# An attention kernel's first unit takes its keys in two parts, the first part's sums scaled and added on PE

## The chip, the cores and the metric

The kernel runs on one core of a Trainium2 chip. The metric is the device time of one execution in microseconds (us); the time given is the median of several runs. Its engines are called PE (matrix products), DVE (vector), ACT (scalar, exponentials), POOL (general) and SP (issues transfers).

## What is computed

Two transformer layers over 2048 rows of 128 values: a first attention-like block and a mixture of experts, then causal softmax attention with 16 heads of 8 dimensions, then a second mixture of experts with a capacity. The change touches the attention alone:

```python
q, k, v = (proj(Wq, bq), proj(Wk, bk), proj(Wv, bv))      # 16 heads, DK = 8
scores = jnp.einsum('bhqd,bhkd->bhqk', q, k) / np.sqrt(DK)
scores = jnp.where(causal[None, None], scores, -1000000000.0)
attn = jax.nn.softmax(scores, axis=-1)
out = jnp.einsum('bhqk,bhkd->bhqd', attn, v)
```

## The kernel before

Attention is worked in 16 units, `UNITS` (line 1186): a unit is `(i, g)`, four heads (group `i`, 0 to 3) and one block `g` of 512 queries, and the blocks go from the last, 3, to the first, so that the longest units come first. A unit `(i, g)` sees the keys of blocks 0 to `g`.

Each unit has two passes. The first finds the maximum of every query's row: PE makes scores with queries on the partitions into one of two double banks `max_ps` (line 1460, `chunk`), and DVE reduces the bank (lines 1633 to 1647). Such a piece is a chunk; `CHUNKS` (line 1203) lists them, 30 for a unit of block 3: 24 full ones of 1024 columns (4 rows of 128 queries, 3 key blocks, 2 pairs of heads), the narrower rests of the diagonal block, and 2 for the diagonal itself. PE may be two chunks ahead of DVE. After a unit's last chunk DVE reduces to `neg_max` (line 1653), POOL splits it into three bf16 parts (`split_max`, line 1737, four instructions, `parts_ready`), PE turns these parts inside a later chunk, the fourth of the next unit (`TURN_DELAY = 3`, `TURNS`, lines 1485 to 1487), DVE copies the turned rows out (line 1631), SP stores them to DRAM (line 1391) and reads them back into three rows of `qop` (line 1397), so that the second pass's products come out with the maximum subtracted.

The second pass goes by steps of 128 keys (`STEPS`, line 1194; 15 for a unit of block 3). In a step PE makes four banks of scores with keys on the partitions (line 1527), ACT takes the exponential (line 1716), and PE adds the products with V and a column of ones into `o_ps` (line 1548). When a unit is done, ACT copies `o_ps` to `o_sb` (`copy_sums`, line 1708), behind the first step of the next unit; SP stores it (line 1404), and at the end of the stage the sums are divided, turned and added to the rows (`finish`, and lines 1660 to 1698), for block 0 directly with `turn_unit`.

PE works in order. Which chunks, products and scores follow one another on it is written out ahead by a planner, `interleave` (line 1231), which walks through the stage with assumed durations: a chunk of 1024 columns costs DVE 1.22 us, a step's products on PE 0.59 for each half, the way of a maximum through DRAM 6.0 (`round_trip`). It returns `slots` (how many chunks and product halves go before each pair of scores), the order of SP's transfers and the places of the `finish` parts. For the first scores PE fills the last ten chunks ahead of them with two empty products each (`keep_busy`, line 1592).

POOL's program in this stage is: wait for the last parts of Q and K in DRAM, issue the 54 loads of the operands of head groups 1 to 3 (`load_rows`, line 1735), then `split_max` for each unit in turn.

Of the kernel before, what the change touches and what calls it, by code (L numbers as in the profile page):

```python
# [18 lines left out]
ALU = mybir.AluOpType  # L19
# [1166 lines left out]
UNITS = [(i, g) for g in reversed(range(NB)) for i in range(NQ)]  # L1186
NU = len(UNITS)
TURN_DELAY = 3
HALVES = 2
# [5 lines left out]
for _u, (_i, _g) in enumerate(UNITS):  # L1195
    STEPS += [(_u, "full", _kt, 0) for _kt in range(4 * _g)] + [(_u, "diag", 4 * _g, 0)]
    STEPS += [(_u, "pack", 4 * _g, 0), (_u, "rest", 4 * _g + 1, 256)]
# [6 lines left out]
for _u, (_i, _g) in enumerate(UNITS):  # L1204
    _own = []
    for _r in range(4):
        _own += [(_u, "full", _r, (_p,), _c, TB) for _c in range(_g) for _p in range(2)]
        if _r:
            _own += [(_u, "rest", _r, _pairs, _g, 128 * _r) for _pairs in (((0, 1),) if _r < 3 else ((0,), (1,)))]
    _own += [(_u, "diag", 0, (_p,), _g, TB) for _p in range(2)]  # L1210
    if _u:
# [3 lines left out]
        TURNS[len(CHUNKS) + TURN_DELAY] = _u - 1  # L1215
    CHUNKS += _own
# [14 lines left out]
def interleave():  # L1231
# [7 lines left out]
    for s, x in enumerate(STEPS):  # L1239
        act_work += [(True, QUAD * s + j) for j in range(QUAD)]  # L1240
        if s in FIRST_STEP and x[0]:
            act_work.append((False, x[0] - 1))
# [3 lines left out]
    while n <= NCH or m < 2 * NS or h < HALVES * NS:  # L1246
# [48 lines left out]
        elif pick == "chunk":  # L1295
# [6 lines left out]
            taken[n] = dve  # L1302
            if n in LAST_CHUNK:
# [4 lines left out]
        elif pick == "scores":  # L1308
            pe += (TB - STEPS[m // 2][3]) * 0.42e-3 + 0.01 + (mask if STEPS[m // 2][1] == "diag" else 0.0)
            given[m] = pe + tail  # L1310
            if n > NCH and len(late) < 3 * (NB - 1) and copied[NQ * (len(late) // 3 + 1) - 1] is not None:
                if len(late) % 3 == 0:
                    begun = max(dve, copied[NQ * (len(late) // 3 + 1) - 1] + 8.0)
# [7 lines left out]
        else:  # L1321
            pe += (TB - STEPS[h // HALVES][3]) / HALVES * 1.9e-3 + move
# [14 lines left out]
def stage_attention(nc, S, A):  # L1337


    with ExitStack() as ctx:  # L1340
# [17 lines left out]
        unit_inv = sb("unit_inv", [128, 4, QUAD])  # L1358
        unit_out = sb("unit_out", [128, 4, QUAD, DK])
# [23 lines left out]

        slots, dma_order, late = interleave()

        @block.sync
        def _(sp):
            def max_rows(u):
# [4 lines left out]
                sp.wait_ge(max_stored, 16 * (u + 1))  # L1393
                if u >= ROWS_AHEAD:
# [11 lines left out]
            def sums(u):  # L1406
                g = UNITS[u][1]
                sp.wait_ge(o_out[0], 64 * (u // 2 + 1))
# [4 lines left out]
            for kind, u in dma_order:  # L1413
                if kind == 0:
                    max_rows(u)
                elif UNITS[u][1]:
# [3 lines left out]
                    if u == 0:  # L1420
# [9 lines left out]
        def _(pe):  # L1430
# [29 lines left out]
            def chunk(n):  # L1460
# [7 lines left out]
                if n - 2 in TURNS:  # L1468
                    pe.wait_ge(turn_done, TURNS[n - 2] + 1)
                bank = max_ps[n % 2]  # L1470
# [7 lines left out]
                else:  # L1478
                    for k, p in enumerate(pairs):
                        for a in range(2):  # L1480
                            last = pe.matmul(bank[:, a, k * width:(k + 1) * width], S.qop[rows(a), 2 * i + p, blk(4 * g + r, 128)],  # L1481
                                             S.kop[rows(a), 2 * i + p, TB * c:TB * c + width], start=(k == 0),
                                             stop=(k == len(pairs) - 1 and (a == 1 or n not in TURNS)))
                if n in TURNS:
                    pe.wait_ge(parts_ready, TURNS[n] + 1)
                    last = turn(TURNS[n], False)
                last.then_inc(scores_ready, 1)
# [769 lines left out]
```

## Time and profile before

| | us |
|---|---|
| median of 3 runs | 836.23 |
| lowest and highest run | 831.66, 840.22 |
| the profiled execution | 835.55 |
| its span | 833.7 |

The span runs from the first to the last instruction that the profile shows; the execution's own time is a little longer. Busy time counts work alone: registers, branches, semaphores and waits are not in it. Lines such as L1716 are lines of the kernel's source. In a timeline, a row stands for one instruction or for several of a kind in a row (x4), with start and duration; what is in brackets is how long the engine stood idle before it, and what released it. All times are counted from the span's start.

### The profile page before, as it was taken

To read this page: it belongs to the slowest core of one execution; us is meant where nothing else is said; L and a number is where in the kernel's file an instruction comes from. 1 tells how busy PE (TensorE), PEld (TensorE's weight loads), DVE (VectorE), ACT (ScalarE), POOL (GpSimd) and SP (SyncE) were. 2 spreads that over 40 slices of the span, in tenths; PEclk is the share of its full clock that TensorE was granted. 3 is DMA by queue.
4 is the path that set the end of the run, shared out by engine and by line. 5 is a ranking of instruction groups with operands and counts; after the bars stand their busy time and mean duration, and the time that the engine had idled before them with its cause. 6 is when DMAs were issued, how large, how long until landed. Compare 5 with 4: busy or idle time off the path is not lost. (4 is left out here: it accounts for less than half of the span.)

```text
span 833.7 us, 16789 instructions
## 1 busy us (share of the span) xinstructions
PE 669.5 (80%) x6419; PEld 339.1 (41%) x6419; DVE 581.3 (70%) x1127; ACT 423.1 (51%) x870; POOL 254.5 (31%) x327
## 2 busy tenths in 40 slices
PE   3867899888557578999999999999997863548994
PEld 2435569777434011323222333333333440125763
DVE  5686664333393997989899999999985438872441
ACT  2442324444226007888979999998886530001220
POOL 2491436777545930000000000000011000026866
PEclk9885899999869568999999999999999885667998
DMA  6001415555333980000000100001000214001632
GB/s 194 0 1 50 150 41 136 162 166 153 102 105 122 126 95 1 3 8 7 2 6 3 32 6 6 3 7 33 8 13 6 77 51 151 2 7 47 141 60 24
DMA packets 31904, 48.10 MB, mean 58 GB/s; under 512 B 8305, under 2 KB 14897, under 8 KB 31826
## 3 DMA queue, kind: packets, MB, share of 16 engines
q1 hardware_dynamic: 22258, 33.52, 13.2%
q0 software_dynamic: 8992, 12.47, 9.2%
q8 instruction: 52, 0.85, 0.4%
q10 hardware_dynamic: 576, 1.05, 0.3%
q14 instruction: 26, 0.21, 0.1%
HBM read 35.77 MB, written 11.30 MB: 56 GB/s over the span
## 5 line engine op out<-in xcount | busy, mean ns | idle before, releaser
L1716 ACT ACTIVATE probs<-st 128x512 f32<-128x512 f32 (+1 forms) x576 | 298.1, 572 | 103.9 <-PE st L1527 77.3
L1642 DVE TENSOR_REDUCE chunk_max<-max 128x2 f32<-128x1024 f32 x192 | 223.6, 1216 | 17.2 <-PE max L1481 15.9
L1548 PE MATMUL o_acc<-probs,v_all 128*9 128x256 f32 (+1 forms) x2688 | 174.3, 351 | 6.0 <-ACT xc_s L1708 3.8
L1481 PE MATMUL max<-kop,qop 48*128 48x512 bf16 (+3 forms) x576 | 102.4, 372 | 21.8 <-DVE chunk_max L1642 18.3
L1745 POOL CAST max_parts<-neg_max 128x16 bf16<-128x16 f32 x16 | 3.2, 203 | 306.7 <-DVE neg_max L1653 306.7
L1527 PE MATMUL st<-qop,kop 51*128 51x512 bf16 (+1 forms) x448 | 85.7, 379 | 7.8 <-ACT probs L1716 4.8
L1548 PEld LDWEIGHTS o_acc<-probs,v_all 128*9 128x9 f32 x2688 | 47.3, 90 | 90.0 <-issue 46.7
L1938 ACT ACTIVATE act_g<-g_ps 128x320 f32<-128x320 f32 x32 | 14.0, 437 | 114.5 <-PE u_ps L1898 114.5
L1527 PEld LDWEIGHTS st<-qop,kop 51*128 51x128 bf16 x448 | 21.7, 93 | 89.8 <-ACT probs L1716 82.2
L1481 PEld LDWEIGHTS max<-kop,qop 48*128 48x128 bf16 x576 | 27.4, 95 | 66.5 <-DVE chunk_max L1642 41.1
L818 PE MATMUL hid<-x_slots,w 128*128 128x128 f32 x312 | 43.1, 281 | 13.7 <-issue 13.5
L962 POOL DMA_INDIRECT x_rows<-h_rows,from_row x39 | 39.5, 1014 | 32.8 <-DVE to_row L915 21.2
L818 PEld LDWEIGHTS hid<-x_slots,w 128*128 128x128 f32 x312 | 37.8, 191 | 18.6 <-issue 18.2
L967 POOL DMA_INDIRECT y_two<-y_rows,to_row x39 | 38.4, 985 | 17.2 <-issue 9.8
L2073 POOL DMA_INDIRECT out<-y_rows,to_row x24 | 36.8, 1532 | 18.9 <-DVE y_rows L2034 11.5
L865 ACT ACTIVATE sd_s<-hid,w 128x128 f32<-128x128 f32 x80 | 22.8, 367 | 38.4 <-PE hid L818 38.4
L2025 DVE TENSOR_TENSOR gated<-act_g,u_ps 128x320 f32<-128x320 f32 x32 | 15.6, 488 | 38.0 <-ACT act_g L1938 38.0
L1639 DVE TENSOR_REDUCE chunk_max<-max 128x8 f32<-128x1024 f32 x32 | 38.7, 1223 | 4.1 <-PE max L1450 3.3
L2063 POOL DMA_INDIRECT x_rows<-h_rows,from_row x24 | 23.7, 988 | 54.0 <-DVE to_row L2009 47.0
L1644 DVE TENSOR_REDUCE chunk_max<-max 128x2 f32<-128x768 f32 x32 | 29.8, 950 | 4.7 <-PE max L1481 4.6
L865 ACT ACTIVATE hid_sb<-hid,w 128x128 f32<-128x128 f32 x76 | 21.7, 368 | 22.2 <-PE hid L818 22.2
L1646 DVE TENSOR_REDUCE chunk_max<-max 128x4 f32<-128x512 f32 (+1 forms) x32 | 30.2, 943 | 1.0 <-PE max L1481 1.0
(327 smaller groups left out, 1064.8 us busy)
## 6 DMA issues: line engine op xcount, KB each, us to landing
w<-in_wx SPq DMA_DIRECT2D x39, 258.0 KB
qk_parts<-parts_sb SPq DMA_DIRECT2D x8, 384.0 KB, 2.5
w_all<-in_wx SPq DMA_DIRECT2D x8, 320.0 KB, 4.7
qop<-qk_parts POOLq DMA_DIRECT2D x36, 64.0 KB, 7.6
h_rows<-hn SPq DMA_DIRECT2D x8, 256.0 KB, 2.3
wgt<-in_wg SPq DMA_DIRECT2D x8, 256.0 KB
wup<-in_wu SPq DMA_DIRECT2D x8, 256.0 KB
wdn<-in_wd SPq DMA_DIRECT2D x8, 256.0 KB
```

The lines of the kernel that those rows point to most:

```text
L818: pe.matmul(hid_ps[f][:, 0:XW], w1[t % XB][:, blk(f, 128)], x_slots[:, t % 3, :], start=True, stop=True).then_inc(hid_ready, 1)
L865: act.activation(hid[FC * p + f][:, 0:XW], hid_ps[f][:, 0:XW], ACT.Gelu, bias=w1[t % XB][:, F + f:F + f + 1]).then_inc(gelu_done, 1)
L962: pool.indirect_dma_start(x_rows[:, t % XG, :], None, A["h_rows0"], bass.IndirectOffsetOnAxis(M.from_row[:, t:t + 1], 0)).then_inc(x_in[t ...
L967: pool.indirect_dma_start(A["y_two0"], bass.IndirectOffsetOnAxis(M.to_row[:, t:t + 1], 0), y_rows[:, t % 3, :], None).then_inc(y_out[t % 3 ...
L1481: last = pe.matmul(bank[:, a, k * width:(k + 1) * width], S.qop[rows(a), 2 * i + p, blk(4 * g + r, 128)], S.kop[rows(a), 2 * i + p, TB * c ...
L1527: pe.matmul(banks[a][:, off:TB], S.kop[rows_max(a), 2 * i + p, blk(kt, 128)], S.qop[rows_max(a), 2 * i + p, TB * g + off:TB * (g + 1)], st ...
L1548: last = pe.matmul(o_ps[32 * j:32 * j + VW, start:stop], S.v_all[:, tile, QUAD * i + j, :], probs[:, s % NPROBS, j, start - back:stop - ba ...
L1639: dve.tensor_reduce(own[:, :, 1, p, :].rearrange("q r a -> q a r"), bank[:, :, :].rearrange("q a (r w) -> q a r w", r=4), AX.X, ALU.max).t ...
L1642: dve.tensor_reduce(own[:, r, 2 + c, p, :], bank[:, :, :], AX.X, ALU.max).then_inc(chunk_done, 1)
L1646: dve.tensor_reduce(own[:, r, 0, :, :].rearrange("q p a -> q a p"), bank[:, :, 0:2 * width].rearrange("q a (p w) -> q a p w", p=2), AX.X, ...
L1716: act.activation(probs[:, s % NPROBS, j, off:TB], st_ps[n % 3][:, off:TB], ACT.Exp, scale=DK ** -0.5).then_inc(st_free, 1)
L2073: pool.indirect_dma_start(A["out"], bass.IndirectOffsetOnAxis(M.to_row[0:n, ST * e + c:ST * e + c + 1], 0), y_rows[0:n, e % 3, c, :], None ...
```

## The change

The first unit, `(0, 3)`, becomes two entries of `UNITS`, each with its own range of key blocks in `KEYS`: unit 0 takes blocks 0 and 1 (16 full chunks, 8 steps), unit 1 block 2 and the diagonal block 3 (14 chunks, 7 steps). There are 17 units; the chunks and steps are in number what they were. Unit 0's maximum is that of its own keys; unit 1's reduction goes over the chunk maxima of both parts, so it is the row's full maximum. Unit 0's sums are copied out by ACT right after its own last step, are turned by PE into free columns of the bank of a later chunk (`FADE_CHUNK`: chunk 43, the fourteenth of unit 2), are multiplied by DVE with `fade`, and are added by PE into the accumulator of unit 1 with 16 products ahead of its last step. `fade` is the exponential of the difference of the two maxima: POOL subtracts, ACT takes the exponential behind unit 1's first step. Both parts use the same rows of `qop`, so SP reads unit 1's maximum in only when all 32 exponentials of unit 0 are done. The planner gets the new order of the copies and small costs for the two additions on PE and DVE.

```diff
-UNITS = [(i, g) for g in reversed(range(NB)) for i in range(NQ)]
+UNITS = [(0, NB - 1)] + [(i, g) for g in reversed(range(NB)) for i in range(NQ)]
+KEYS = [(0, 2, False), (2, NB - 1, True)] + [(0, g, True) for i, g in UNITS[2:]]
...
 TURN_DELAY = 3
+FADE_DELAY = 13
...
 for _u, (_i, _g) in enumerate(UNITS):
-    STEPS += [(_u, "full", _kt, 0) for _kt in range(4 * _g)] + [(_u, "diag", 4 * _g, 0)]
-    STEPS += [(_u, "pack", 4 * _g, 0), (_u, "rest", 4 * _g + 1, 256)]
+    _first, _end, _diag = KEYS[_u]
+    STEPS += [(_u, "full", _kt, 0) for _kt in range(4 * _first, 4 * _end)]
+    if _diag:
+        STEPS += [(_u, "diag", 4 * _g, 0), (_u, "pack", 4 * _g, 0), (_u, "rest", 4 * _g + 1, 256)]
...
     _own = []
+    _first, _end, _diag = KEYS[_u]
     for _r in range(4):
-        _own += [(_u, "full", _r, (_p,), _c, TB) for _c in range(_g) for _p in range(2)]
-        if _r:
+        _own += [(_u, "full", _r, (_p,), _c, TB) for _c in range(_first, _end) for _p in range(2)]
+        if _r and _diag:
             _own += [(_u, "rest", _r, _pairs, _g, 128 * _r) for _pairs in (((0, 1),) if _r < 3 else ((0,), (1,)))]
-    _own += [(_u, "diag", 0, (_p,), _g, TB) for _p in range(2)]
+    if _diag:
+        _own += [(_u, "diag", 0, (_p,), _g, TB) for _p in range(2)]
+    if _u == 2:
+        _wide = [c for c in _own if c[2] == 3 and c[1] == "rest"][0]
+        _own.remove(_wide)
+        _own.insert(FADE_DELAY, _wide)
...
         TURNS[len(CHUNKS) + TURN_DELAY] = _u - 1
+    if _u == 2:
+        FADE_CHUNK = len(CHUNKS) + _own.index(_wide)
...
         act_work += [(True, QUAD * s + j) for j in range(QUAD)]
-        if s in FIRST_STEP and x[0]:
-            act_work.append((False, x[0] - 1))
+        if s == LAST_STEP[0] or (s in FIRST_STEP and x[0] > 1):
+            act_work.append((False, max(x[0] - 1, 0)))
...
             taken[n] = dve
+            if n == FADE_CHUNK:
+                pe, dve, taken[n] = pe + 0.5, dve + 0.4, dve + 0.4
...
             given[m] = pe + tail
-            if n > NCH and len(late) < 3 * (NB - 1) and copied[NQ * (len(late) // 3 + 1) - 1] is not None:
+            if n > NCH and len(late) < 3 * (NB - 1) and copied[NQ * (len(late) // 3 + 1)] is not None:
                 if len(late) % 3 == 0:
-                    begun = max(dve, copied[NQ * (len(late) // 3 + 1) - 1] + 8.0)
+                    begun = max(dve, copied[NQ * (len(late) // 3 + 1)] + 8.0)
...
         else:
-            pe += (TB - STEPS[h // HALVES][3]) / HALVES * 1.9e-3 + move
+            pe += (TB - STEPS[h // HALVES][3]) / HALVES * 1.9e-3 + move + (1.2 if h == HALVES * LAST_STEP[1] else 0.0)
...
         unit_inv = sb("unit_inv", [128, 4, QUAD])
+        fade = sb("fade", [128, 4, QUAD])
+        faded = sb("faded", [128, 4, QUAD, VW])
...
+        def early_sums(t):
+            return max_ps[FADE_CHUNK % 2][:, t // 2, 384 + 36 * (t % 2):420 + 36 * (t % 2)]
+
...
                 sp.wait_ge(max_stored, 16 * (u + 1))
+                if u == 1:
+                    sp.wait_ge(st_free, QUAD * FIRST_STEP[1])
...
                 g = UNITS[u][1]
-                sp.wait_ge(o_out[0], 64 * (u // 2 + 1))
+                sp.wait_ge(o_out[0], 64 * (u // 2))
...
                     max_rows(u)
-                elif UNITS[u][1]:
+                elif u and UNITS[u][1]:
...
                         sums(u)
-                    if u == 0:
+                    if u == 1:
...
                     pe.wait_ge(turn_done, TURNS[n - 2] + 1)
+                if n - 2 == FADE_CHUNK:
+                    pe.wait_ge(divided, 1)
...
                                              S.kop[rows(a), 2 * i + p, TB * c:TB * c + width], start=(k == 0),
-                                             stop=(k == len(pairs) - 1 and (a == 1 or n not in TURNS)))
+                                             stop=(k == len(pairs) - 1 and (a == 1 or n not in TURNS) and n != FADE_CHUNK))
...
                     last = turn(TURNS[n], False)
+                if n == FADE_CHUNK:
+                    pe.wait_ge(o_free, 1)
+                    for t in range(4):
+                        last = pe.matmul(early_sums(t), o_sb[:, 0, blk(t, 128)], S.ident.rearrange("p (j c) -> p j c", c=32)[:, :, 0:VW],
+                                         start=False, stop=(t % 2 == 1))
...
                     pe.wait_ge(st_free, QUAD * (s + 1))
+                if h == HALVES * LAST_STEP[1]:
+                    pe.wait_ge(divided, 1)
+                    for t in range(4):
+                        for j in range(QUAD):
+                            pe.matmul(o_ps[32 * j:32 * j + VW, blk(t, 128)], faded[:, t, j, :], S.ident, start=False, stop=False)
...
                 elif part == 0:
-                    pe.wait_ge(divided, NB - g)
+                    pe.wait_ge(divided, NB + 1 - g)
...
                     take_turn(TURNS[n])
-                bank, p, own = max_ps[n % 2], pairs[0], chunk_max[:, u % 2, :, :, :, :]
+                if n == FADE_CHUNK:
+                    dve.wait_ge(o_zeroed, 5)
+                    for t in range(4):
+                        last = dve.tensor_tensor(faded[:, t, :, :], early_sums(t).rearrange("p (j c) -> p j c", c=VW),
+                                                 fade[:, t, :].unsqueeze(2).to_broadcast([128, QUAD, VW]), ALU.mult)
+                    last.then_inc(divided, 1)
+                bank, p, own = max_ps[n % 2], pairs[0], chunk_max[:, max(u, 1) % 2, :, :, :, :]
...
                     if u >= 2:
-                        dve.wait_ge(parts_ready, u - 1)
+                        dve.wait_ge(parts_ready, max(u - 1, 2))
+                    first, end = (2 + KEYS[0][0], 2 + KEYS[0][1]) if u == 0 else (0, g + 2)
                     dve.tensor_reduce(neg_max[:, u % 2, :, :, :].rearrange("q r p a -> q r (p a)"),
-                                      chunk_max[:, u % 2, :, 0:g + 2, :, :].rearrange("q r c p a -> q r (p a) c"), AX.X, ALU.max,
+                                      own[:, :, first:end, :, :].rearrange("q r c p a -> q r (p a) c"), AX.X, ALU.max,
...
                     act.wait_ge(unit_turned, u - NU + 3)
-                elif u >= 2:
-                    act.wait_ge(o_out[u % 2], 64 * (u // 2))
+                elif u == 2:
+                    act.wait_ge(scores_ready, FADE_CHUNK + 1)
+                elif u > 2:
+                    act.wait_ge(o_out[u % 2], 64 * (u // 2 - (u + 1) % 2))
...
                     act.activation(probs[:, s % NPROBS, j, off:TB], st_ps[n % 3][:, off:TB], ACT.Exp, scale=DK ** -0.5).then_inc(st_free, 1)
-                if s == FIRST_STEP[u] and u:
+                if s == LAST_STEP[0]:
+                    copy_sums(0)
+                if s == FIRST_STEP[1]:
+                    act.wait_ge(parts_ready, 2)
+                    act.activation(fade[:, :, :], fade[:, :, :], ACT.Exp, scale=DK ** -0.5).then_inc(o_zeroed, 1)
+                if s == FIRST_STEP[u] and u > 1:
...
                 pool.wait_ge(neg_max_ready, u + 1)
+                if u == 1:
+                    pool.tensor_tensor(fade[:, :, :], neg_max[:, 1, :, :, :].rearrange("q r p a -> q r (p a)"),
+                                       neg_max[:, 0, :, :, :].rearrange("q r p a -> q r (p a)"), ALU.subtract)
...
     A["qk_parts"] = nc.dram_tensor("qk_parts", (2, 3, DK, H, NT), BF16, kind="Internal").ap()
-    A["max_rows"] = nc.dram_tensor("max_rows", (NQ * NB, 2, 3, 2, TB), BF16, kind="Internal").ap()
+    A["max_rows"] = nc.dram_tensor("max_rows", (NU, 2, 3, 2, TB), BF16, kind="Internal").ap()
```

## Rows read from the trace of the kernel before

**Rows 1.** The page's slices (40 of 20.8 us), busy tenths.
```profile
PE   3867899888557578999999999999997863548994
...
DVE  5686664333393997989899999999985438872441
ACT  2442324444226007888979999998886530001220
```

**Rows 2.** Busy time by stretch; its first line names the columns.
```profile
core 0: us, PE busy (x) PEld busy (x) DVE busy (x) ACT busy (x) POOL busy (x), PEclk, DMA share, GB/s
269.08:302.60 33.52, 18.06 (x86) 4.13 (x84) 33.14 (x30) 0.00 (x0) 28.87 (x53) 0.54 0.99 120
314.56:355.70 41.14, 38.19 (x443) 10.75 (x443) 35.07 (x33) 33.64 (x64) 0.85 (x4) 0.92 0.01 2
...
340.00:600.00 260.00, 248.79 (x3355) 80.70 (x3349) 240.57 (x237) 228.18 (x441) 9.82 (x46) 0.98 0.04 10
622.30:688.00 65.70, 50.07 (x699) 27.48 (x698) 30.64 (x75) 35.82 (x76) 5.07 (x8) 0.87 0.14 44
```

**Rows 3.** DVE's timeline: start us, us, instruction, count, idle before and its releaser.
```profile
269.08 13.66 DVE L1642 TENSOR_REDUCE chunk_max<-max 128x2 f32<-128x1024 f32 x12 [0.65 <-PE max L1481]
...
302.64 0.30 DVE L1653 TENSOR_REDUCE neg_max<-chunk_max 128x16 f32<-128x80 f32 x1
...
306.46 0.28 DVE L1631 CAST max_turned<-max 48x128 bf16<-48x128 f32 x1
306.67 0.67 DVE L1646 TENSOR_REDUCE chunk_max<-max 128x4 f32<-128x512 f32 x1
307.27 6.86 DVE L1642 TENSOR_REDUCE chunk_max<-max 128x2 f32<-128x1024 f32 x6
315.20 2.42 DVE L1642 TENSOR_REDUCE chunk_max<-max 128x2 f32<-128x1024 f32 x2 [1.08 <-PE max L1481]
```

**Rows 4.** POOL's timeline, its first and last load and the first split.
```profile
268.20 3.49 POOL L1735 DMA_DIRECT2D qop<-qk_parts  x6 [4.44 <-POOLq L999]
...
296.31 1.64 POOL L1735 DMA_DIRECT2D kop<-qk_parts  x3
303.01 0.20 POOL L1745 CAST max_parts<-neg_max 128x16 bf16<-128x16 f32 x1 [5.06 <-DVE neg_max L1653]
...
303.86 0.22 POOL L1751 TENSOR_TENSOR max_parts<-max_rest,max_parts 128x16 bf16<-128x16 f32 x1
```

**Rows 5.** Timeline of SP and PE around the first scores.
```profile
306.77 0.32 SPq L1391 DMA_DIRECT2D max_rows<-max_turned  x1
...
311.49 1.68 SPq L1397 DMA_DIRECT2D qop<-max_rows  x2
...
314.56 0.39 PE L1527 MATMUL st<-qop,kop 51*128 51x512 bf16 x2 [1.71 <-DMA qop<-max_rows]
```

**Rows 6.** Landing of SP's stores (line 1391); DMA share after the first one.
```profile
DMA to landing us min/median/max: 1.4/1.4/4.7
...
309.00:309.50 0.50, 0.46 (x2) 0.00 (x0) 0.50 (x1) 0.00 (x0) 0.00 (x0) 1.00 0.15 9
```

**Rows 7.** Timeline, from the second unit's turn to the third's.
```profile
346.37 0.27 DVE L1631 CAST max_turned<-max 48x128 bf16<-48x128 f32 x1
...
348.09 1.44 SPq L1397 DMA_DIRECT2D qop<-max_rows  x2
...
352.85 0.38 PE L1527 MATMUL st<-qop,kop 51*128 51x512 bf16 x2
...
384.69 0.28 DVE L1631 CAST max_turned<-max 48x128 bf16<-48x128 f32 x1
```

**Rows 8.** Timeline of PE and ACT in the tail: operations of the kinds added.
```profile
672.67 0.62 PE L1548 MATMUL o_acc<-probs,v_all 128*9 128x128 f32 x16
677.71 1.08 PE L1559 MATMUL max<-consts_s,xc_s 128*128 128x36 f32 x8 [0.72 <-ACT xc_s L1708]
...
677.06 0.60 ACT L1708 ACTIVATE xc_s<-o_acc 128x512 f32<-128x512 f32 x1 [0.75 <-PE o_acc L1548]
```

## The prediction, made before the change was run

> **What bounds the kernel now.** The page's slices come first [rows 1]. From slice 17 to slice 30 (a slice is 20.8 us) PE shows 9, DVE 8 or 9 and ACT 7 to 9: this is the attention stage, and three engines work in lockstep in it. In slices 14 and 15 ACT shows 0 while DVE shows 9: the first unit's scan for its maximum, with nothing for ACT to do, while transfers load the other units' operands.
>
> The busy time by stretch gives the sizes [rows 2]. From 314.56, when the first scores are made, to 355.70 PE is busy 38.19 of 41.14 us, DVE 35.07, ACT 33.64. From 340 to 600 it is PE 248.79 of 260, DVE 240.57, ACT 228.18. So PE is the fullest (96%) and DVE close behind. Over the first scan, 269.08 to 302.60, it is DVE that has no gap: 33.14 of 33.52, while PE idles nearly half of it and ACT all.
>
> The DVE timeline shows the scan itself [rows 3]: 12 full chunks of keys in 13.66 us, 1.14 each; the unit's maximum at 302.64; three chunks of the next unit; the turned maximum copied at 306.46; the first waits for PE from 315.20 on. POOL's timeline [rows 4] is the view that decides here. POOL issues 54 loads of operands back to back, from 268.20 to 297.95 (the last group starts at 296.31 and takes 1.64), and only then stands idle 5.06 us for the maximum. Its split of the maximum, four instructions, takes 303.01 to 304.08: 1.07 us.
>
> SP stores the turned maximum at 306.77, reads it back into qop from 311.49, and PE makes the first scores at 314.56 [rows 5]: 8.1 us after the turned copy. The store's landing took 4.7 us here against a median of 1.4, and the DMA engines, full over the whole scan (share 0.99), were empty only by 309.5 [rows 2, 6]. Later the same round trip has no such neighbour: turn at 346.37, read issued at 348.09 for 1.44 us [rows 7]. With 3.07 us from issue to scores, as at 311.49 to 314.56 [rows 5], that is 4.8 us from the turn.
>
> **The change part by part.** Unit 0 becomes two: key blocks 0 and 1 (16 full chunks, 8 steps), and block 2 with the diagonal (14 chunks, 7 steps). The 30 chunks and 15 steps are the same work; what moves is when the first maximum is known. I compare one landmark, the moment at which unit (1, 3), the second group of heads, makes its first scores: 352.85 now [rows 7], chunk 67 being just taken. It starts with about the same chunks behind it in both kernels, since its maximum is still turned in chunk 63 and what is left of the stage after it is the same work. PE being 96% busy behind it, a delay there has nothing to vanish in, and I carry it to the end at full price.
>
> Step 1, the maximum. 16 chunks from 269.08 at 1.14 are 18.2 us, the reduction 0.30 [rows 3]: 287.6. That is 15.0 earlier than 302.6.
>
> Step 2, POOL. The loads are not moved, and the split of unit 0 stands behind them on POOL. It starts at 298.0, not 287.6, and ends 1.07 later, at 299.1. Of 15.0 us, 5.0 are left.
>
> Step 3, DVE. The turn rides in chunk 19 (the fourth of the second part), and PE waits for the split inside that chunk with chunks 20 and on behind it. DVE takes 16 to 18 by 291.0 and then has nothing until PE has turned at 299.3. That is a stall of 8.3 us on the engine that had no gap in this stretch. ACT has nothing to cover it with and PE is what stands.
>
> Step 4, the round trip. Turned copy at 299.3 + 0.3, store issued 299.9. The DMA engines are full until about 309, so I take for the landing the 4.7 of the loaded row: 304.6. The read then runs under load too. Quiet it is 3.07, and with the store's excess of 3.3 added it is 6.4; I take a little over halfway, 5.4, since only part of it falls before the engines empty: first scores at 310.0 (4.6 earlier than 314.56; bounds 304.4, all quiet, and 313, both landings late by another 2). PE is in order, and which chunks go ahead of the first scores is written out by the planner, which allows the same 6 us for every round trip. Now the turn is in chunk 33, and DVE takes 7 chunks from it on before the scores (33 to 39, the last ending at 314.1 [rows 3]); so with the turn in chunk 19 chunks 20 to 25 go ahead, which fill DVE to 307.3, and chunk 26 stands behind the scores and reaches DVE 0.6 after them. Where the present kernel has 40 chunks behind it at this point, this one has 26: 14 fewer, 4.6 us earlier.
> A page bears on this: the Trainium skill, DMA: Bandwidth & Descriptors, Queues, rings and completion order, says that each DMA engine goes round the queues it has work for, packet by packet. By that rule SP's store waits for packets and not for POOL's backlog; that is rival (a), and the total would be 841.5. The landing of 4.7 us against 1.4 in the quiet stretches speaks against its being free.
>
> Step 5, from the first scores to the turn in chunk 63. By DVE alone: a unit's 30 chunks keep it busy 33.14 us [rows 2], 1.10 each. Chunks 26 to 29 are 4.4, unit (1, 3) with a turn and a maximum 33.7, three full ones 3.4. With the fade's four multiplications (0.17 each; the nearest row is a copy of 128 columns in 0.28 [rows 3], these are 36 wide) that is 42.2, from 310.6: 352.8. That is the lower bound. With PE shared, the next unit's 30 chunks take 38.3 (turn to turn, 346.37 to 384.69 [rows 7]), so 1.28 per chunk and 48.5 for 38. This stretch has 15 steps for 38 chunks where the present one has 16 for 33, so DVE is fuller and PE less: I take 42.2 + 3.1 = 45.3. What the 3.1 stands for is seen in the waits of DVE at 315.20 and after and in the PE clock of 0.92 [rows 2, 3].
>
> Step 6, the seam between the parts. SP may read the second part's maximum in only when all 32 exponentials of the first are done. PE's scores of step 8 stand behind that read: 3.07 us with PE in order, of which DVE's two banks hide about 2. Then ACT copies the first part's sums (0.60 [rows 8]) behind the products of its own last step, with nothing to do meanwhile: about 2 us, free as long as ACT waits for unit (1, 3) anyway. In the fade chunk PE turns the sums with 4 matmuls, 0.54 us (8 take 1.08 [rows 8]), behind the copy; DVE waits for ACT's exponential of the fade, which is queued behind the four exponentials of step 8 (2.2 us), where two banks hide again most. At the last step PE adds the faded sums, 16 matmuls of 128 columns, 0.62 [rows 8]. The seam costs the chunks 1 to 5 us, the value taken is 2.8. POOL's subtraction of 0.2 and the extra unit's turn (0.3) and maximum are in the rounding.
>
> Sum: 310.6 + 45.3 + 2.8 = 358.7 for the turn in chunk 63, against 346.37. With the 4.8 of a quiet round trip, unit (1, 3) starts at 363.5 against 352.85: 10.6 us later. ACT and PE could have been there earlier: 15 steps, of which 16 took 41.1 [rows 2], are over by 348.5, and with the seam 353. They wait some 10 us for a maximum that is not there. The gain of 4.6 us at the start buys nothing, since the chunks behind it are 14 fewer: this is the core of my forecast. The profiled execution took 835.55 us, its span 833.7; the median of the three runs is 836.23. From 835.9, halfway, 10.6 more are 846.5, and the rivals are counted from 835.9 too.
>
> **Rivals.** (a) A quick round trip and a smooth seam. SP's packets pass between POOL's, the first scores are there by 304.4, and chunk 26 follows DVE's own pace at 307.3, not 310.6. With a seam of 1 the turn in chunk 63 comes at 353.6, unit (1, 3) at 358.4: 5.6 later than now, 841.5. For it speaks that SP has a queue of its own, against it the 4.7 us. The page named in step 4 would have it so.
> (b) On the other side: POOL does not hold the split. Spans on POOL are rough, and if its issues only queued up transfers and the split ran when the maximum is there, at 287.9, step 3's stall would vanish. The turn in chunk 19 comes at 291.3, the store is issued at 291.6, the scores come at 302.7 under full load (4.7 + 6.4) or at 296.1 quiet, chunk 26 at 303.3 or, by DVE's pace, 298.7. With step 5 at its lower bound and no seam, unit (1, 3) starts 47.0 later (42.2 + 4.8): 350.3 or 345.7, so 2.6 or 7.2 earlier, 833.3 or 828.7; I take 831. From a split at 289.9 on each us later costs one, so it decides at about 294.7. Against it stand 54 issues without a gap on one in-order engine [rows 4].
> (c) The chunks behind the seam crawl: 38 at the 1.28 of shared PE (48.5), a seam of 5, and the store waiting for the whole backlog (scores at 312). The turn comes at 312.6 + 48.5 + 5.0 = 366.1, unit (1, 3) 18 us later than now: 854.
> (d) The delay is made up later, because PE has idled in the wait and the planned order lets the chunks run ahead in it, or in the tail, where PE is busy 50.07 of 65.70 [rows 2]. Then the end moves by 0 to 4: 838. Against it: before that point the order is written out, DVE and not PE is short in the wait, and in the tail ACT's last copy (677.06 [rows 8]) ends the work in the order planned.
>
> **How the numbers follow.** The forecast (843 to 850) has 0.48, (a) 0.18, (c) 0.13, (d) 0.14, (b) 0.07. The range takes the forecast, (a), the far half of (d) and the near half of (c): 838.5 to 852.5, which comes close to 0.8. One per cent, 8.4 us, is about what a measurement of this kernel can tell from no change (three runs went from 831.66 to 840.22); so slower means over 844.6. That holds for most of the forecast and for (c): 0.55. Faster by over 1% (under 827.8) needs a little more than (b)'s best: 0.05. The rest, 0.40, is (a), (d), (b)'s better part and the near edge of the forecast.
>
> **What would show it.** Step 2: POOL's first cast at 298.0, right behind the last load. Step 3: one gap of about 8 us on DVE near 291 to 299.5. Step 4: first scores near 310, the store's landing 4.7 or more. Step 5 and 6: the turn in chunk 63 at 355 to 362, a wait of PE for qop of about 3 us between steps 7 and 8, and a wait of ACT of some 10 us before unit (1, 3). Were that last wait missing, or the cast at 288, the forecast falls. If all is as told up to 363 and the total still stays under 840, the carrying to the end at full price was wrong.

## The result and the profile after

| | us |
|---|---|
| before, median of 4 runs (over all sessions 828.29 to 840.61) | 833.94 |
| after, median of 4 runs (855.97 to 863.51) | 860.51 |
| ratio, 95% interval | 1.0303 (1.0261 to 1.0345) |
| profiled execution after, its span | 863.51, 861.6 |

The change makes the kernel 3.0% slower. The forecast was slower, 846.5 with a range up to 852.5: the sign holds, but the time is 14 us over it and 8 over the range's upper end (10.6 us more than before were forecast, 26.6 are measured). The stage starts at 272.93 in this profile and at 269.08 in the one before [rows 3]; that lies in code which no kernel here changes (it varied from 268.8 to 275.0 over all profiles). So from here on times are counted from DVE's first chunk: T+.

DVE's timeline after, to the turn in chunk 63 (start us, us, instruction, count, idle before), answering to [rows 3] and [rows 7]:

```profile
272.93 18.19 DVE L1681 TENSOR_REDUCE chunk_max<-max 128x2 f32<-128x1024 f32 x16 [0.65 <-PE max L1504]
291.16 0.19 DVE L1693 TENSOR_REDUCE neg_max<-chunk_max 128x16 f32<-128x32 f32 x1
291.26 3.68 DVE L1681 TENSOR_REDUCE chunk_max<-max 128x2 f32<-128x1024 f32 x3
303.25 0.28 DVE L1664 CAST max_turned<-max 48x128 bf16<-48x128 f32 x1 [8.32 <-PE max L1478]
...
309.68 2.35 DVE L1681 TENSOR_REDUCE chunk_max<-max 128x2 f32<-128x1024 f32 x2
317.15 0.96 DVE L1683 TENSOR_REDUCE chunk_max<-max 128x2 f32<-128x768 f32 x1 [5.12 <-PE max L1504]
318.44 0.96 DVE L1683 TENSOR_REDUCE chunk_max<-max 128x2 f32<-128x768 f32 x1 [0.33 <-PE max L1504]
321.78 1.23 DVE L1678 TENSOR_REDUCE chunk_max<-max 128x8 f32<-128x1024 f32 x1 [2.38 <-PE max L1471]
...
340.83 1.23 DVE L1681 TENSOR_REDUCE chunk_max<-max 128x2 f32<-128x1024 f32 x1 [3.20 <-PE max L1504]
342.96 2.36 DVE L1681 TENSOR_REDUCE chunk_max<-max 128x2 f32<-128x1024 f32 x2 [0.91 <-PE max L1504]
346.63 0.50 DVE L1673 TENSOR_TENSOR faded<-max,fade 128x36 f32<-128x36 f32 x4 [1.31 <-PE max L1513]
...
363.90 3.49 DVE L1681 TENSOR_REDUCE chunk_max<-max 128x2 f32<-128x1024 f32 x3 [1.97 <-PE max L1504]
...
374.25 0.27 DVE L1664 CAST max_turned<-max 48x128 bf16<-48x128 f32 x1
```

The first unit's maximum is there at T+18.4, 15.4 sooner than before; but the turn in chunk 63 comes at T+101.3 and not T+77.3. DVE waits 8.32 us for the turn, 5.12 for the first scores, 3.20 at the seam (where the second part follows the first), and a good deal between. POOL's timeline, answering to [rows 4]: the split starts with the last load's end.

```profile
300.15 1.64 POOL L1782 DMA_DIRECT2D kop<-qk_parts  x3
301.79 0.21 POOL L1795 CAST max_parts<-neg_max 128x16 bf16<-128x16 f32 x1
```

SP's timeline, store and read of the first three maxima, answering to [rows 5]:

```profile
303.57 0.32 SPq L1410 DMA_DIRECT2D max_rows<-max_turned  x1
313.15 1.68 SPq L1418 DMA_DIRECT2D qop<-max_rows  x2
329.31 0.33 SPq L1410 DMA_DIRECT2D max_rows<-max_turned  x1
337.30 1.44 SPq L1418 DMA_DIRECT2D qop<-max_rows  x2
...
374.55 0.32 SPq L1410 DMA_DIRECT2D max_rows<-max_turned  x1
378.13 1.45 SPq L1418 DMA_DIRECT2D qop<-max_rows  x2
```

The first store takes 9.6 us to the read behind it, twice that of [rows 5], and the third 3.6, with little else in transfer. The second maximum is stored at 329.31 but read only at 337.30, behind the 32nd exponential. PE's timeline has the three scores that wait for these reads, with the clock's effect in their lengths:

```profile
316.18 0.61 PE L1555 MATMUL st<-qop,kop 51*128 51x512 bf16 x2 [5.42 <-DMA qop<-max_rows]
...
340.18 0.39 PE L1555 MATMUL st<-qop,kop 51*128 51x512 bf16 x2 [3.31 <-DMA qop<-max_rows]
...
344.67 1.92 PE L1513 MATMUL max<-consts_s,xc_s 128*128 128x36 f32 x8
...
362.03 1.06 PE L1571 MATMUL o_acc<-consts_s,faded 128*9 128x128 f32 x32 [0.19 <-ACT probs L1758]
...
380.92 0.61 PE L1555 MATMUL st<-qop,kop 51*128 51x512 bf16 x2 [0.59 <-DMA qop<-max_rows]
```

ACT's timeline: the copy behind the first part, and the wait for unit (1, 3).

```profile
342.43 0.60 ACT L1750 ACTIVATE xc_s<-o_acc 128x512 f32<-128x512 f32 x1 [5.21 <-PE o_acc L1581]
...
381.62 1.08 ACT L1758 ACTIVATE probs<-st 128x512 f32<-128x512 f32 x2 [19.64 <-PE st L1555]
```

Busy time by stretch (columns as in [rows 2]): from the turn in chunk 63 to ACT's last copy, and from there to the end.

```profile
374.25:704.67 330.42, 307.31 (x4168) 109.44 (x4168) 278.99 (x312) 272.04 (x532) 15.75 (x62) 0.95 0.06 15
704.67:861.60 156.93, 101.02 (x500) 62.93 (x502) 81.70 (x350) 16.19 (x35) 63.06 (x55) 0.74 0.26 61
```

And the kernel before:

```profile
346.37:677.06 330.69, 308.67 (x4272) 111.39 (x4268) 279.15 (x312) 276.65 (x543) 15.75 (x62) 0.97 0.06 15
677.06:833.70 156.64, 99.22 (x502) 62.06 (x502) 81.85 (x350) 16.18 (x35) 63.05 (x55) 0.79 0.26 61
```

330.42 against 330.69 and 156.93 against 156.64: behind chunk 63 the two are the same. All of the stage's loss, 24.0 us, lies in the first 101 us. There DVE has nearly the same work, 72.69 us against the 71.15 of the kernel before (shown at the end of the experiments), but idles 28.6 us against 6.1:

```profile
272.92:374.25 101.33, 69.00 (x586) 19.21 (x585) 72.69 (x73) 32.19 (x62) 31.58 (x66) 0.70 0.38 48
```

The rest of the 27.9 between the spans (3.8) lies ahead of the stage.

### The profile page after: what moved, and what is told of

Its sections match the earlier page's. It is cut to its first block and busy times, and to the rows that moved or that the text cites. A ratio compares the mean times of both kernels' runs of the same rounds, so it can differ in the third digit from the quotient of the medians.

```text
span 861.6 us, 16896 instructions
## 1 busy us (share of the span) xinstructions
PE 680.2 (79%) x6457; PEld 345.0 (40%) x6460; DVE 581.2 (67%) x1133; ACT 424.3 (49%) x872; POOL 256.1 (30%) x332
## 3 DMA queue, kind: packets, MB, share of 16 engines
q1 hardware_dynamic: 22340, 33.55, 12.8%
## 5 line engine op out<-in xcount | busy, mean ns | idle before, releaser
L1555 PE MATMUL st<-qop,kop 51*128 51x512 bf16 (+1 forms) x448 | 87.5, 387 | 15.5 <-DMA qop<-max_rows 9.3
L1555 PEld LDWEIGHTS st<-qop,kop 51*128 51x128 bf16 x448 | 21.8, 93 | 102.1 <-ACT probs L1758 86.3
L2113 POOL DMA_INDIRECT x_rows<-h_rows,from_row x24 | 23.7, 988 | 54.0 <-DVE to_row L2059 47.0
L1685 DVE TENSOR_REDUCE chunk_max<-max 128x4 f32<-128x512 f32 (+1 forms) x32 | 30.2, 944 | 0.4 <-PE max L1504 0.3
```

The source lines that it names most:

```text
L1555: pe.matmul(banks[a][:, off:TB], S.kop[rows_max(a), 2 * i + p, blk(kt, 128)], S.qop[rows_max(a), 2 * i + p, TB * g + off:TB * (g + 1)], st ...
L2113: pool.indirect_dma_start(x_rows[0:rows, n, :], None, A["h_rows1"], bass.IndirectOffsetOnAxis(M.from_row[0:rows, n:n + 1], 0)).then_inc(x_ ...
```

## The experiments

Each row gives the first scores and the landmark (turned copy in chunk 63), from the first chunk, in the profiled execution of each kernel (us); the time is the median of its runs.

| run | first scores | landmark | between | time, ratio to before |
|---|---|---|---|---|
| before, first profile | 45.5 | 77.3 | | |
| before, second profile (b0) | 44.3 | 75.0 | | 832.4 |
| after | 43.2 | 101.3 | 58.1 | 860.51, 1.0303 |
| e1 split before last loads | 39.9 | 96.1 | 56.2 | 856.87, 1.0269 |
| e2 loads after first read | 29.2 | 87.2 | 58.0 | 844.78, 1.0122 |
| e6 loads after both reads | 29.1 | 83.4 | 54.3 | 841.24, 1.0107 |
| e8 and order knows second read | 29.2 | 82.4 | 53.2 | 840.41, 1.0086 |
| e7 and more chunks per step | 30.1 | 76.7 | 46.6 | 837.03, 1.0043 (1.0011 to 1.0075) |
| e9 still more chunks | 31.3 | 77.6 | 46.2 | 835.27, 1.0024 (1.0000 to 1.0048) |
| e3 no fade work | 44.5 | 99.5 | 55.0 | 858.28, 1.0293 |
| e4 no second read | 43.7 | 96.7 | 53.0 | 859.20, 1.0304 |
| e10 order alone | 43.8 | 96.0 | 52.2 | 854.88, 1.0232 |
| e11 16 empty products | 44.3 | 102.1 | 57.8 | 858.02, 1.0270 |
| e12 28 empty products | 44.4 | 99.7 | 55.2 | 860.89, one run |
| b2 before, quiet read | 43.7 | 73.1 | | 832.23, 0.9979 (0.9947 to 1.0011) |
| b3 and more chunks per step | 43.8 | 70.8 | | 827.42, 0.9916 (0.9888 to 0.9944) |

**What stands in front of the first scores.** e1 and e2 move the first split among POOL's loads:

```diff
-            for i in range(1, NQ):
-                load_rows(i)
-            for u in range(NU):
+            for i in range(1, NQ - 1):
+                load_rows(i)
+            split_max(0)
+            load_rows(NQ - 1)
+            for u in range(1, NU):
                 split_max(u)
```


> The changed kernel with one edit: POOL does the first split after 36 of its 54 loads, where it comes just in time, and issues the last 18 behind it. Landmark: DVE's turned copy in chunk 63, counted from its first chunk: 77.3 us in the kernel before, 101.3 in the changed one; what follows it has the same length in both. Theory A (what stands in front of the first scores sets the loss: POOL's queue, then SP's way through full DMA engines): the gap of 8.3 us on DVE is gone, the store still lands in about 9 us under load, the first scores come 35 after the first chunk and not 43, the landmark at about 93, the time 8 under the changed kernel's. Theory B (the seam between the two parts and the written-out order set it, and the engines would only wait elsewhere): the landmark stays above 98.

```diff
-            for i in range(1, NQ):
-                load_rows(i)
-            for u in range(NU):
+            load_rows(1)
+            split_max(0)
+            pool.wait_ge(max_rows_in[0], 32)
+            load_rows(2)
+            split_max(1)
+            load_rows(3)
+            for u in range(2, NU):
+                split_max(u)
```


> The changed kernel with POOL's loads put around the first two splits: group 1, split of unit 0, then wait until its maximum has been read in, group 2, split of unit 1, group 3. The DMA engines are then empty when SP stores and reads the first maximum. Theory A: no gap of 8.3 us, the store lands in 1.4 us as in the quiet stretches, the first scores come as soon as chunk 25 lets them, about 34 after the first chunk, the wait of DVE for PE there (5.1) shrinks to 1, and the landmark comes at about 86: 15 under the changed kernel, some 9 over the one before. Theory B: the landmark stays above 95.

e1's turn comes at T+22.3 and not 30.3, so the stall of 8 us is gone, but the store still waits 8.4 us under load, and only 5.2 reach the landmark (8 were expected; the first scores came at 39.9 and not 35, the time fell by some 3). e2's store and read are quiet (1.4 us to the read), the first scores come 14.0 earlier, and the landmark 14.1 earlier, about the 15 of theory A (which had the first scores at 34). That the stretch behind the first scores is as long as before, 58.0 against 58.1, is chance: two changes in it cancel. Up to unit 1's turn it is 2.5 shorter (10.3 for 12.8), as PE doesn't stand idle ahead of the first scores and its clock stays up (see The clock); from there to the landmark it is 2.5 longer (47.7 for 45.2), as the second read fell among the loads (next).

**The seam.** e3 leaves out the turn, the scaling and the adding of the first part's sums (the three blocks that name `early_sums` and `faded`), so the first part's sums are missing from its result; e4 leaves out the second read and PE's wait for it, so the second part's scores have the first part's maximum:

```diff
                 if u == 1:
-                    sp.wait_ge(st_free, QUAD * FIRST_STEP[1])
+                    return
```


> The changed kernel without the fade's own work: PE doesn't turn the first part's sums and doesn't add them, DVE doesn't scale them, and PE doesn't wait for their copy; so the first part's sums are left out of the result. ACT's copy and everything else stays. Theory A: the fade's work costs the landmark 3 (PE 1.9 at the low clock, DVE's wait 1.3 and 0.5, PE 1.1 at the last step): 98. Theory B: the seam as a whole costs 8 or more and most of it is this: 94 or less.

> The changed kernel in which SP does not read unit 1's maximum into qop (the second part's scores use the first part's maximum, while the fade is scaled as before, so the sums are not the right ones): neither SP nor PE waits there. Theory A: the wait of PE of 3.3 us at the seam and ACT's of 5.2 behind it go, and with them the low clock that follows (8 us at half clock, some 3 lost): the landmark comes 4 to 5 earlier, 97. Theory B: the seam is the cause, the landmark comes 8 or more earlier. If it moves by under 2, DVE was not short there.

Counted from the first scores the fade's work is worth 3.1 us and the second read 5.1. In the times of two runs each (1 to 2 us) that is hardly seen, as the start of the stage varies by more. In e2 the second read fell among the last loads and held DVE 7.19 us, where it waited 3.20 in the changed kernel:

```profile
327.81 1.22 DVE L1681 TENSOR_REDUCE chunk_max<-max 128x2 f32<-128x1024 f32 x1 [7.19 <-PE max L1504]
```

e6 puts `pool.wait_ge(max_rows_in[1], 32)` ahead of the last 18 loads. e8 adds this to the planner:

```diff
+            if m == 2 * FIRST_STEP[1]:
+                ready["scores"] = drawn[2 * m - 1] + 3.2
```


> The changed kernel with POOL's loads put as in the second experiment, and the last 18 of them only after the second maximum has been read in too. There that read fell among the loads, and DVE waited 7.2 us at the seam against 3.2 in the changed kernel. Theory A (each wait is a transfer's, and transfers are slow under load): the wait at the seam is 3.2 again, the landmark (turned copy in chunk 63, counted from the first chunk; 77.3 before, 101.3 changed, 87.2 in the second experiment) comes at 83, the time 4 under the second experiment's. Theory C (the order written out for PE sets the pace from the first scores on): it stays at 86 or more.

> As the kernel before it, and the planner is told that unit 1's scores can't come before the last exponential of unit 0 plus 3.2 us; so the products of step 7 and four more chunks go ahead of them on PE. Theory A: DVE has these chunks in the wait, ACT's copy no longer stands behind the read, and the landmark comes 3 to 4 earlier, 79 to 80. Theory C: as the number of chunks by the last step of unit 1 is nearly the same (55 for 54), the chunks are only moved, and the landmark moves by under 1.5.

e6 gains the 3.8 that the load had cost. e8 gains 1.0 of the 3 to 4 that theory A wanted: chunks put into the wait are only moved, as theory C had it.

**The order.** e7 changes what the planner believes of DVE (0.97 us for a full chunk in place of 1.22), and puts the fade at `FADE_DELAY = 20`; e10 is the changed kernel with these two edits alone, e9 goes on to 0.75, 0.05 and 24. The edit of e7 and e10:

```diff
-            dve = max(dve, pe + tail + seen) + chunk_columns(n) * 1.04e-3 + 0.155
+            dve = max(dve, pe + tail + seen) + (chunk_columns(n) * 0.85e-3 + 0.1 if n < 64 else chunk_columns(n) * 1.04e-3 + 0.155)
```


> As the kernel before it, and the planner takes 0.97 us for a full chunk on DVE and not 1.22 up to chunk 63, so it puts more chunks beside each step: 63 and not 55 are ahead of the last scores of unit 1. The fade sits seven chunks later. Theory C (the order is short of chunks beside the steps, so DVE waits first and ACT afterwards): the wait of ACT before unit (1, 3), 20 us in the changed kernel, shrinks to under 6, and the landmark comes at 76 to 77. Rival D (PE has no room beside the steps): the landmark comes no earlier than in the kernel before it, or what follows it is longer by as much.

> The changed kernel with POOL's queue as it is, and only the planner's 0.97 us for a full chunk on DVE up to chunk 63, with the fade seven chunks later: what the order is worth by itself, with the late first scores. Theory C: the steps have 61 chunks beside them and not 54, the landmark (101.3 in the changed kernel) comes at 94 to 96, the wait of ACT before unit (1, 3) at 12 or less. Theory A: with 26 chunks behind it at the first scores DVE is short whatever the order, the landmark stays at 99 or more.

> The split kernel with quiet reads, the planner knowing the second read, and 69 chunks ahead of the last scores of unit 1 (63 in the seventh experiment), the fade eleven chunks later than in the changed kernel: the best that the two parts may give. Theory C, that both kernels have one floor, DVE's own work up to the landmark (71.2 us, here with the fade and one more maximum 72.4): the landmark comes at 73.5 to 75, and the time not under that of the kernel with one first unit, quiet read and the same cure of the order (landmark 70.8, 0.9916 of the time before). Theory F (an early start of the steps pays once nothing stalls): under 70.8 and faster than it.

Theory C holds: 5.8 us of the 58.1 by itself (e10), 6.5 between e8 and e7, though ACT's wait before unit (1, 3) stayed at 6.5 in e7, where under 6 was expected. Rival D falls: behind the landmark e7 has 328.8 us to ACT's last copy, no more than the 330.7 of the kernel before. e9 places still more and gets no further (46.2, landmark 77.6, where 73.5 to 75 was expected). In it DVE is busy 71.67 of the 77.56 us, so it is still 5.9 off its own work; its longest wait is for ACT's exponential of the fade, behind the seam:

```profile
337.20 0.50 DVE L1675 TENSOR_TENSOR faded<-max,fade 128x36 f32<-128x36 f32 x4 [3.15 <-ACT fade L1765]
```

**The clock.** e11 and e12 put `keep_busy(16)` and `keep_busy(28)` ahead of the first scores.

> The changed kernel with 16 empty products on PE between the last chunk ahead of the first scores and these, in the time in which PE stood idle 5.4 us and its clock fell to half for 8 us. If the low clock costs what it seems (steps at 1.9 us and more in place of 2.2 for two pairs; matmuls at 0.61 and 1.04 in place of 0.39 and 0.62), the clock is 1.0 from the first scores on, the 32nd exponential comes 2 to 3 us sooner after them, and the landmark comes 2 to 3 earlier, 98 to 99. Rival: the chunks wait for something else, and only ACT's waits move; the landmark stays within 1.

> The changed kernel with 28 empty products on PE ahead of the first scores (the run with 16 left 2.5 us of idleness behind them, and the clock fell all the same: 0.50 from 318 to 322). At 0.21 us each they reach to within a us of the read's landing. If the low clock costs the chunks time, the clock stays 1.0 there, the 10th exponential comes 2 us sooner after the first scores than in the changed kernel, and the turn of unit 1 (12.8 after the first scores there) comes 2 to 3 sooner; the landmark in chunk 63 then 2 to 3 sooner after the first scores than 58.1. Rival: it stays 57 to 58, because the second wait takes it back.

In e11 the empty products ended 2.8 us ahead of the scores and the granted clock fell all the same (first fence, e11), so its expectation missed and it doesn't show what the clock costs. In e12 it held (second fence; stretch, PE, PEld, DVE, ACT, POOL busy, clock, DMA share, GB/s):

```profile
318.00:322.00 4.00, 3.63 (x32) 1.07 (x32) 1.19 (x2) 3.26 (x6) 0.00 (x0) 0.50 0.00 0
```

```profile
318.00:322.00 4.00, 2.87 (x17) 0.79 (x15) 1.92 (x2) 2.21 (x5) 0.00 (x0) 1.00 0.00 0
322.00:326.00 4.00, 4.00 (x63) 1.47 (x64) 2.44 (x2) 3.54 (x7) 0.00 (x0) 1.00 0.00 0
```

Unit 1's turn comes 10.3 us after the first scores and not 12.8, the landmark 55.2 and not 58.1. e2, e6 and e8, in which PE doesn't stand idle ahead of the first scores either, have the same 10.3 at a clock of 1.00; the changed kernel, e1, e3, e4 and e11, in which the clock fell, have 12.2 to 13.0. So the first of the two low-clock stretches costs some 2.5. In e12's time, one run, nothing of it is seen.

**The kernel before, treated the same way.** b0 is it unchanged. b2 has `split_max(0)` and the wait for its read ahead of `load_rows(3)`; b3 has the planner's full chunk at 0.95e-3 and 0.1 too.

> The kernel before, unchanged, for a second profile: the landmark is at 77.3 us from the first chunk again within 0.5, and the moment of the first chunk (269.1 in the first profile, 268.8 to 275.0 in those of the other kernels) shows how much of the differences between profiles lies ahead of the stage, in code that no kernel here changes: anything from 266 to 275.

> The kernel before, and POOL issues its last 18 loads only after the first maximum has been read in. The store then lands in 1.4 us and not 4.7. Theory A: the first scores come up to 3 us earlier (45.5 after the first chunk before), as far as the chunks ahead of them let them, the landmark at 75 to 76 and the time 1 to 2 lower. Theory C: with the order unchanged the steps only start earlier and the chunks gain nothing; the landmark stays within 1 of 77.3.

> The kernel before with the quiet first read, and the planner's time for a full chunk on DVE at 1.07 us up to chunk 63. By what bounds it (DVE's own work up to the landmark is 71.2 us) it can't come earlier than about 71.5. Expected: landmark 72 to 73 as in the kernel with the quiet read alone (73.1), time within 0.3% of that one; if PE has no room, the first scores of unit (1, 3) come later and the last copy (403.3 there) too.

b0's expectation missed: the landmark was 75.0 and not within 0.5 of 77.3, and ACT's last copy came at T+403.9 where the first profile has T+408.0. Two profiles of one kernel thus differ by 2 to 4 us in this stage (its first store landed in 3.5 us, not 4.7), so single landmarks are good to about that, and e3, e8 and e12 by themselves are within it or just outside. Part of the difference goes with the clock. Behind the first scores it was 0.50 from 316.0 to 322.6 in the first profile, for about 4 us in b0 and never in b2, and from there to the landmark it took 31.8, 30.6 and 29.4 us. b2's landmark of 73.1 is thus below what either theory gave it, but its time shows no change that can be measured. b3 is 0.8% faster than the kernel before, more than its expectation had (within 0.3% of b2, landmark 72 to 73). Up to its landmark at 70.8 DVE is busy nearly all of the time, so next to nothing is left to gain there but by less work for DVE. The kernel before, first profile, and b3:

```profile
269.08:346.37 77.29, 58.14 (x448) 13.78 (x448) 71.15 (x67) 26.89 (x50) 30.56 (x61) 0.74 0.51 62
```

```profile
273.93:344.78 70.85, 54.48 (x414) 13.86 (x412) 70.31 (x67) 24.57 (x46) 30.39 (x61) 0.74 0.51 68
```

## Why the prediction was right or wrong

- Steps 1 to 3 were right to a few tenths: the maximum at T+18.4 (predicted 18.5), the split right behind the last load, a gap of 8.32 (8.3), the turned copy at T+30.3 (30.2 to 30.5).
- Step 4 was undersized: 4.7 was taken for the store's landing from a row in which the load ended within 3 us. With the loads in flight for longer it took 9.6, 8.4 (e1) and 10.1 (e10). The first scores came at T+43.2 and not 40.9: 2.3 short. The scores ran behind chunk 25, as foreseen. Rival (a), packets passing each other so that the trip is quick, did not come. The Trainium skill (DMA: Bandwidth & Descriptors, Queues, rings and completion order) has each DMA engine go round its queues packet by packet; the trace agrees at least that the store need not wait until the engines are empty, as e1's landed at 306.0 with them full to 312. But it took 8.4 us, as long as POOL's own loads (7.0 to 8.4 from issue to landing), and in the changed kernel, e3, e10 and e11 it landed 1 to 2 us after the engines had emptied. So whether it waited for its turns or for what had been issued ahead of it stays open.
- Step 5 failed, and it is the main miss. It reckoned 45.3 from chunk 26 to the turn in chunk 63; with the 0.6 ahead of that chunk and the 2.8 of step 6 that is 48.7 from the first scores, and 58.1 was measured. The term was built as DVE's own work plus 3.1 for waits, on the ground that DVE is fuller and PE less full here than before. But PE's order does not follow who is full: it has 54 chunks ahead of the last scores of unit 1, and the rest behind them, so DVE waits while there are steps and ACT (19.64 us) when there are none. The order alone is worth 5.8 (e10). The step puts PE's clock of 0.92 in the kernel before into the 3.1, but has no term for the stretches at half clock behind the new waits: some 2.5 for the first (e12). The rows that the 3.1 was read from had such a stretch too, so not all of that 2.5 was left out.
- Step 6 was undersized: 2.8 for the seam, where the second read is worth 5.1 (e4) and the fade's work 3.1 (e3). The 4 turns are 8 instructions and took 1.92 at half clock, the 16 additions 32 instructions and 1.06, where 0.54 and 0.62 were reckoned from rows that count instructions. These worths overlap; with the order, the reads and the planner's knowledge cured together (e7) the stretch is 46.6, under the 48.7 of the forecast. One after another the cures bring the landmark from 101.3 to 87.2 (e2), 83.4 (e6), 82.4 (e8) and 76.7 (e7), about where the kernel before has it (77.3 and 75.0).
- The round trip behind chunk 63 was 6.7 (374.25 to 380.92) and not 4.8: the store took 3.6 to land and not 1.4 (3.2 to 3.6 in e6, e8 and e10 too, 1.4 in the others), for a reason that no run shows. Unit (1, 3) started at T+108.0 against 83.8, so 24.2 later where 10.6 were forecast: 2.3 + 9.4 + 1.9 make the 13.6 between them.
- That the delay is carried to the end at full price was right: 23.7 at ACT's last copy (431.7 against 408.0). Rival (d) is out. Rival (b) is out by the cast at 301.79. Rival (c), 854, was nearest, for the crawl that it names, and was still too small. Of the signs listed, PE's wait for qop between the parts came as told (3.31 for about 3); ACT's wait before unit (1, 3) was twice as long as told (19.64 for some 10).
- The core of the forecast, that an early start of the steps buys nothing with 14 chunks fewer behind it, is borne out by the cured kernels: e9, with the first scores 13 to 14 us sooner than before, has the landmark where the kernel before has it and its time at 1.0024 (1.0000 to 1.0048); b3, with one first unit, is faster than either. DVE's own work up to the landmark is 71.67 us in e9 and 70.31 in b3, whose landmark is at 70.8, so even without a wait the split's landmark would not come ahead of b3's. e9 does not reach that bound: it is 5.9 above it, 3.15 of this at the seam.

What stays open: the worth of the second stretch at half clock, behind the seam, was not tried by itself, nor was the fade's exponential moved, for which e9 waits; and the 3.8 us ahead of the stage are within what single profiles differ by.

## What to carry to other kernels

Before a result is made earlier, look at each in-order queue that it passes (here POOL behind 54 issues, then SP through full transfer engines), and at what the fullest engine must still do before the next result: starting the consumer early gains nothing if the producer's scan stays as long. A hand-written order keeps its old ratio of producer to consumer work when the start moves, and has to be planned again with durations taken from the trace: that, with the quiet read, gained 0.8% on the kernel before, and the split gained nothing. Take a transfer's price under load from a row that was under load to its end, and count a loop's additions in instructions of the trace, not of the source.

## What the runs showed of the hardware that was not expected

SP's store of 12 KB took 1.4 us in most places with the transfer engines empty (3.2 to 3.6 for the third store of the changed kernel, e6, e8 and e10), and 8.4 to 10.7 with POOL's loads in flight. In the changed kernel PE stood idle 5.4 us from 310.8 on, and its granted clock was 0.50 from about 313.8 to 323.5, the last 7 us of it behind the first scores. In e11 it stood idle 2.8 us, and the clock was 0.50 from about 317 to 323.3. In e12, with PE at work right up to the scores, it stayed at 1.00 up to the seam. But in the kernel before, where PE stood idle only 1.7 us ahead of the first scores and 0.6 in b0, it fell for 6.6 and 4 us as well.
